# Feed-forward attention on Trainium2: roots, scalings and ties moved to GpSimd, and the transposed maxima moved to the side work's bank

### What does this kernel compute?

```python
# x: (4, 1024, 128)
x = x + attn_a(layernorm(x))   # windowed attention
x = x + ffn(layernorm(x))
x = x + attn_b(layernorm(x))   # causal attention
x = x + ffn(layernorm(x))      # the same feed-forward layer again

def ffn(x):                    # the change acts here
    q, k, v = x @ qw + qb, x @ kw + kb, x @ vw + vb     # 16 query heads, 4 key heads, of 8
    p = softmax(q @ k.T / sqrt(8))                      # over all 1024 keys of the batch
    src = rmsnorm(x + (p @ v) @ ow + ob, norm1_w)       # w * (v * rsqrt(mean(v * v) + 1e-6))
    probs = sigmoid(src @ gate_w)                       # 8 experts
    _, sel = top_k(probs, 2)                            # of equal ones the lower expert first
    w = probs[sel] / (sum(probs[sel]) + 1e-6)           # 0 beyond an expert's capacity
    src = src + sum(w * (gelu(src @ w1[e]) @ w2[e]))    # over the chosen experts e
    return rmsnorm(src, norm2_w)
```

### What does the change do?

The rows' means and roots, with exponent -0.5, are computed by GpSimd, and so are the scaling of the next batch's tokens (`normed_pool`), that of the source rows (`scaled_pool`, two passes), the masking and adding of ties, and the copy of the next values. VectorE's and ScalarE's parts in them are gone, with ScalarE's square roots. VectorE still scales the first batch's tokens in the setup section and the final rows. The source pieces come right after the projections, and the two scaling pieces leave the order unless no batch follows. The transpose of a unit's maxima goes to bank 7, three half steps after the last maxima, and whatever takes bank 7 waits until its last content was read. The ring of maxima banks runs on from unit to unit.

```diff
-            scaled = [("scaled", 0), ("scaled", 1)]
             normed = [("normed", 0), ("normed", 1), ("zt", 0), ("zt", 1)]
             project = [("q", 0), ("q", 1), ("kv", 0), ("kv", 1), ("v", 0), ("high", 0), ("high", 1)]
-            choice = [("source", 0), ("source", 1), ("logits", 0), ("gate", 0), ("gate", 1)]
+            source = [("source", 0), ("source", 1)]
             middle = [("middle", 0), ("middle", 1)]
-            ranks = [("gate", 2), ("gate", 3), ("gate", 4)]
+            choice = [("logits", 0), ("gate", 0), ("gate", 1), ("gate", 2), ("tied", 0), ("gate", 4)]
             weights = [("count", 0), ("gate", 5), ("gate", 6)]
             return ((last + power if tail else []) + (moments if more else []) + [("root", 0)]
-                    + ((normed + project) if more else []) + (scaled if tail else []) + (middle if more else [])
-                    + (choice + ranks + weights if tail else []))
+                    + ((normed + project) if more else [("scaled", 0), ("scaled", 1)]) + (source if tail else [])
+                    + (middle if more else []) + (choice + weights if tail else []))
...
+        def read_by(piece):
+
+            kind, c = piece
+            return {"heads": ("att", c + 1), "turn": ("aT", c + 1), "mix": ("src", c + 1), "source": ("srcT", c + 1),
+                    "logits": ("ex", 1), "zt": (ln_zT, c + 1), "q": ("qf", c + 1), "kv": ("kvf", c + 1), "v": ("vn", 1),
+                    "count": ("pos", 2), "shift": ("lo2", c + 1)}[kind]
+
+        BANKED = ("heads", "turn", "mix", "source", "logits", "zt", "q", "kv", "v", "count", "shift")
+
+        def bank_read(pe, before):
+
+            last = [piece for piece in before if piece and piece[0] in BANKED][-1:]
+            for piece in last:
+                done, value = read_by(piece)
+                pe.wait_ge(F[done] if isinstance(done, str) else done, value)
...
-            elif kind == "root":
-                if tail:
-                    act.wait_ge(F["ss"], NT)
-                    act.activation(sd[:, :], ss[:, :], ACT.Sqrt, scale=1.0 / P, bias=rms_eps).then_inc(F["sd"], 1)
-                if more:
-                    norm_root(act)
...
+        def root_pool(pool, dst, made, ready):
+
+            pool.wait_ge(made, ready)
+            return pool.tensor_tensor(dst, dst, minus_half.to_broadcast(list(dst.shape)), ALU.pow)
+
+        def mean_root_pool(pool):
+            pool.wait_ge(ln_mv, NT)
+            pool.tensor_scalar(rstd[:, :], mv[:, :, 1], LN_EPS, None, ALU.add).then_inc(ln_sd, 1)
+            root_pool(pool, rstd[:, :], ln_sd, 1).then_inc(ln_rs, 1)
+
+        def normed_pool(pool, b):
+            pool.wait_ge(ln_rs, 1)
+            pool.wait_ge(F["zob"], 1)
+            for c in range(2):
+                tiles, shape = slice(4 * c, 4 * c + 4), [P, 4, P]
+                xs = x[:, bass.ds(b * T + c * HALF, HALF)].rearrange("p (j f) -> p j f", f=P)
+                pool.tensor_tensor(z[:, tiles, :], xs, mv[:, tiles, 0:1].to_broadcast(shape),
+                                   ALU.subtract).then_inc(F["cen"], 1)
+                pool.wait_ge(F["cen"], c + 1)
+                pool.tensor_tensor(z[:, tiles, :], z[:, tiles, :], rstd[:, tiles, None].to_broadcast(shape),
+                                   ALU.mult).then_inc(ln_z, 4)
+
+        def scaled_pool(pool):
+            pool.wait_ge(F["ss"], NT)
+            pool.tensor_scalar(rs[:, :], ss[:, :], 1.0 / P, RMS_EPS, ALU.mult, ALU.add).then_inc(F["sd"], 1)
+            root_pool(pool, rs[:, :], F["sd"], 1).then_inc(F["rs"], 1)
+            pool.wait_ge(F["rs"], 1)
+            for c in range(2):
+                tiles, shape = slice(4 * c, 4 * c + 4), [P, 4, P]
+                pool.tensor_tensor(src[:, tiles, :], src[:, tiles, :], rs[:, tiles, None].to_broadcast(shape),
+                                   ALU.mult).then_inc(F["sca"], 1)
+                pool.wait_ge(F["sca"], c + 1)
+                pool.tensor_tensor(src[:, tiles, :], src[:, tiles, :], f_n1[:, None, :].to_broadcast(shape),
+                                   ALU.mult).then_inc(F["nrm"], 4)
+
+        def final_roots_pool(pool):
+            for c in range(2):
+                half = slice(4 * c, 4 * c + 4)
+                pool.wait_ge(F["ss2"], 4 * c + 4)
+                pool.tensor_scalar(rs[:, half], ss[:, half], 1.0 / P, RMS_EPS, ALU.mult, ALU.add).then_inc(F["sd2"], 1)
+                root_pool(pool, rs[:, half], F["sd2"], c + 1).then_inc(F["rs2"], 1)
+
+        def tied_pool(pool):
+            tf, bf = ties[:, :, :].rearrange("p a b -> p (a b)"), beats[:, :, :].rearrange("p a b -> p (a b)")
+            pool.wait_ge(F["sel"], 2)
+            pool.tensor_tensor(tf, tf, lower[:, :], ALU.mult).then_inc(F["sel"], 1)
+            pool.wait_ge(F["sel"], 3)
+            pool.tensor_tensor(bf, bf, tf, ALU.add).then_inc(F["sel"], 1)
...
-            elif kind == "scaled":
+            elif kind == "normed" and first:
                 if c == 0:
-                    dve.wait_ge(F["sd"], 1)
-                    dve.reciprocal(rs[:, :], sd[:, :]).then_inc(F["rs"], 1)
-                dve.wait_ge(F["rs"], 1)
+                    dve.wait_ge(ln_rs, 1)
                 for j in tiles:
-                    dve.scalar_tensor_tensor(src[:, j, :], src[:, j, :], rs[:, j:j + 1], f_n1[:, :], ALU.mult,
-                                             ALU.mult).then_inc(F["nrm"], 1)
-            elif kind == "normed":
-                if c == 0 and not first:
-                    dve.wait_ge(F["zob"], 1)
-                norm_scaled(dve, b, c)
+                    dve.tensor_scalar(z[:, j, :], x_tile(b, j), mv[:, j, 0:1], rstd[:, j:j + 1],
+                                      ALU.subtract, ALU.mult).then_inc(ln_z, 1)
...
-            if k or 2 * n + 1 >= MAX_BANKS:
-                pe.wait_ge(F["mxd"], k * NM + 2 * n + 2 - MAX_BANKS)
-            if n == 0 and k:
-                pe.wait_ge(F["lo2"], k)
+            i = k * NM + 2 * n
+            if i + 1 >= MAX_BANKS:
+                pe.wait_ge(F["mxd"], i + 2 - MAX_BANKS)
             for r in range(2):
                 rows = slice(TILE * r, TILE * r + SHIFT)
-                pe.matmul(PS[:, MAX_AT + (2 * n + r) % MAX_BANKS, :], q_op[rows, 2 * u + p, qt * P:(qt + 1) * P],
+                pe.matmul(PS[:, MAX_AT + (i + r) % MAX_BANKS, :], q_op[rows, 2 * u + p, qt * P:(qt + 1) * P],
                           k_op[rows, u, half * HALF:(half + 1) * HALF], start=True, stop=True).then_inc(F["mx"], 1)
 
         def shift_tensor(pe, k):
             pe.wait_ge(F["m"], k + 1)
-            pe.transpose(PS[0:REP * NT, MAX_AT, 0:P], m_tok[:, :], ident[:, :]).then_inc(F["mt"], 1)
+            pe.transpose(PS[0:REP * NT, 7, 0:P], m_tok[:, :], ident[:, :]).then_inc(F["mt"], 1)
...
-        def shift_vector(dve, u, k):
+        def tokens_vector(dve, k):
             dve.wait_ge(F["mxd"], (k + 1) * NM)
             if k:
                 dve.wait_ge(F["mt"], k)
             dve.tensor_reduce(m_tok[:, :], mpart[:, :].rearrange("p (m k) -> p m k", k=2), AX,
                               ALU.max).then_inc(F["m"], 1)
 
+        def shift_vector(dve, u, k):
             dve.wait_ge(F["mt"], k + 1)
-            dve.tensor_scalar(sh[:, u, 0, :], PS[0:REP * NT, MAX_AT, 0:P], -1.0, None, ALU.mult).then_inc(F["hi2"], 1)
+            dve.tensor_scalar(sh[:, u, 0, :], PS[0:REP * NT, 7, 0:P], -1.0, None, ALU.mult).then_inc(F["hi2"], 1)
             dve.wait_ge(F["hi2"], k + 1)
-            dve.scalar_tensor_tensor(sh[:, u, 1, :], PS[0:REP * NT, MAX_AT, 0:P], -1.0, sh[:, u, 0, :], ALU.mult,
+            dve.scalar_tensor_tensor(sh[:, u, 1, :], PS[0:REP * NT, 7, 0:P], -1.0, sh[:, u, 0, :], ALU.mult,
...
+        LATER = 3
+
         def maxima_plan(more):
 
             units = F_KV if more else F_KV - 1
-            plan, done, ahead = [], 0, 2 * (2 * NP * 4 // AHEAD // 2)
+            plan, done, ahead = [[] for slot in range(2 * NS)], 0, 2 * (2 * NP * 4 // AHEAD // 2)
             for slot in range(2 * NS):
-                now = []
-                if done and done % NP == 0 and plan[-1] and plan[-1][-1] == (done // NP - 1, NP - 1):
-                    now.append((done // NP - 1, None))
                 due = slot * AHEAD // 4 + 1 if slot < ahead // 2 else NP + 1 + (slot - ahead // 2) * PACE // 4
-                while done < min(due, NP * units) and (NP - 1) not in [n for _, n in now]:
-                    now.append(divmod(done, NP))
+                while done < min(due, NP * units):
+                    plan[slot].append(divmod(done, NP))
                     done += 1
-                plan.append(now)
-            assert done == NP * units and plan[-1] == []
+                    if done % NP == 0:
+                        plan[slot].append((done // NP - 1, "tokens"))
+                        plan[slot + LATER].append((done // NP - 1, "shift"))
+            assert done == NP * units
             return plan
...
+            turned = []
+
```

(83 more changed lines are left out.)

### What did one profiled run look like?

One profiled execution on the slowest core, in us unless ns is written; L12 is line 12 of the kernel. 1 busy time (PEld: TensorE's weight loads), 2 busy tenths in 40 slices (PEclk: granted clock), 3 DMA queues, 4 the chain that ended last, 5 costly groups with the idle time before them and its releaser, 6 DMA issues.

```text
span 4015.4 us, 67960 instructions
## 1 busy us (share of the span) xinstructions
PE 3270.4 (81%) x24402; PEld 1877.8 (47%) x24402; DVE 2922.6 (73%) x8469; ACT 1988.8 (50%) x3734; POOL 716.3 (18%) x542
## 2 busy tenths in 40 slices
PE   4676665388888898887999999999478888888887
PEld 4665655122225233255776767777222225234245
DVE  4978988688885867724786867777788894876823
ACT  2323332177774765853333333333178674774762
POOL 3122221100000100000554544454110000000000
PEclk8778887599999999998999999999689999999998
DMA  2010110200010000000000000000200000010000
GB/s 61 1 32 1 32 32 1 62 17 20 2 33 3 14 23 1 2 1 33 1 1 1 1 1 1 1 1 1 61 17 20 1 29 8 5 32 1 2 1 22
DMA packets 65616, 58.10 MB, mean 14 GB/s; under 512 B 15040, under 2 KB 49152, under 8 KB 65280
## 3 DMA queue, kind: packets, MB, share of 16 engines
q1 hardware_dynamic: 65280, 53.78, 5.0%
HBM read 41.03 MB, written 12.19 MB: 13 GB/s over the span
## 4 chain that ended last, share of the span: by engine, by line
PE 56%; DVE 28%; ACT 5%; issue 5%; SPq 2%; DMA 2%; PEld 1%; PEldq 0%; DVEq 0%; another core or an unknown queue 0%; ACTq 0%; POOL 0%; POOLq 0%
DVE mpart L1154 12%; PE ps L1219 8%; PE ps L1338 6%; PE ps L1579 6%; PE ps L1327 6%; PE ps L1607 5%; PE ps L1207 5%; PE ps L1140 5%; DVE work L652 4%; DVE best L649 3%; PE ps L1593 3%; PE ps L1490 3%; ACT probs L1312 2%; PE ps L561 2%; PE ps L1494 1%
## 5 line engine op out<-in xcount | busy, mean ns | idle before, releaser
L1154 DVE TENSOR_REDUCE mpart<-ps 128x1 f32<-128x512 f32 x2048 | 1258.9, 681 | 200.8 <-PE ps L1140 189.5
L1312 ACT ACTIVATE probs<-ps 128x512 f32<-128x512 f32 x2048 | 1112.7, 597 | 363.2 <-PE ps L1207 320.1
L1219 PE MATMUL ps<-probs,v_aug 128*32 128x256 f32 x8192 | 674.2, 402 | 19.5 <-ACT attT L1304 10.6
L1140 PE MATMUL ps<-k_op,q_op 62*128 62x512 bf16 x2048 | 427.9, 414 | 201.8 <-DVE mpart L1154 147.7
L1207 PE MATMUL ps<-q_op,k_op 64*128 64x512 bf16 x2048 | 414.0, 401 | 107.5 <-ACT probs L1312 42.0
L1635 ACT ACTIVATE c_p<-ps,c_shift 128x128 f32<-128x128 f32 (+7 forms) x256 | 190.3, 743 | 529.9 <-DVE c_shift L1679 529.8
L1382 DVE SCALAR_TENSOR_TENSOR src<-ps,wt,src 128x128 f32<-128x128 f32 x512 | 144.1, 344 | 399.9 <-PE ps L1338 399.9
L1207 PEld LDWEIGHTS ps<-q_op,k_op 64*128 64x128 bf16 x2048 | 99.2, 93 | 559.4 <-ACT probs L1312 422.1
L1725 POOL TENSOR_TENSOR c_p<-c_p,c_rec 128x128 f32<-128x128 f32 (+7 forms) x256 | 293.2, 1146 | 265.5 <-DVE c_rec L1686 264.8
L1219 PEld LDWEIGHTS ps<-probs,v_aug 128*32 128x32 f32 x8192 | 165.1, 109 | 320.6 <-issue 240.3
L1607 PEld LDWEIGHTS ps<-c_pT,c_v 128*128 128x128 f32 x2304 | 286.4, 192 | 56.9 <-issue 49.0
(11 more groups left out here) (230 smaller groups left out, 4781.0 us busy)
## 6 DMA issues: line engine op xcount, KB each, us to landing
q_op<-q_dram SPq DMA_DIRECT2D x384, 32.0 KB
v_win<-v_dram SPq DMA_DIRECT2D x32, 320.0 KB, 7.2
q_dram<-q_part SPq DMA_DIRECT2D x24, 256.0 KB, 2.1
k_op<-k_dram SPq DMA_DIRECT2D x64, 48.0 KB
v_dram<-v_tok SPq DMA_DIRECT2D x4, 512.0 KB, 3.5
f_w<-in_L_ffn_w SPq DMA_DIRECT2D x2, 1024.0 KB
k_op<-k_dram SPq DMA_DIRECT2D x64, 32.0 KB
q_op<-sh SPq DMA_DIRECT2D x128, 4.0 KB, 1.8
```

The costliest lines, as they stand in the source:

```text
L1140: pe.matmul(PS[:, MAX_AT + (2 * n + r) % MAX_BANKS, :], q_op[rows, 2 * u + p, qt * P:(qt + 1) * P], k_op[rows, u, half * HALF:(half + 1) * ...
L1154: dve.tensor_reduce(mpart[:, col:col + 1], PS[:, MAX_AT + (2 * n + r) % MAX_BANKS, :], AX, ALU.max).then_inc(F["mxd"], 1)
L1219: ins = pe.matmul(PS[32 * h:32 * h + 32, 6, cols], v_aug[:, kt, u, :], probs[:, g % 2, h, cols], start=(kt == 0 and part == 0), stop=(kt = ...
L1312: act.activation(probs[:, g % 2, h, :], PS[:, i % SCORE_BANKS, :], ACT.Exp, scale=scale).then_inc(F["p"], 1)
```

### How long did it take before?

| what | value |
|---|---|
| time, median of 3 runs | 4029.56 us (4022.46 to 4031.93) |
| the profiled execution | 4017.22 us, span 4015.4 us |
| TensorE (PE) busy | 3270.4 us, 81% |
| VectorE (DVE) busy | 2922.6 us, 73% |
| ScalarE (ACT) busy | 1988.8 us, 50% |
| GpSimd (POOL) busy | 716.3 us, 18% |
| chain that ended last, by engine | PE 56%, DVE 28%, ACT 5%, issue 5% |

### Faster or slower?

The edit saved 1.7% of the run time.

| | before | after |
|---|---|---|
| time, median | 4026.01 us (4021.47 to 4031.93) | 3957.56 us (3952.80 to 3962.56) |
| profiled execution | 4017.22 us | 3962.56 us |
| the eight attention stages, first to last exponential | 1573.4 us | 1498.1 us |
| in them, TensorE's clock granted at half | 79.6 us in 22 stretches | 40.8 us in 10 stretches |
| the two last sections, up to their experts | 26.1, 26.4 us | 33.2, 33.3 us |

The ratio is 0.9829, with a 95% interval of 0.9807 to 0.9851: 68.5 us faster by the medians. The forecast of 3984 us was counted from 4029.56 us, the median of three runs of the kernel before. The stages in the table are read from the start times in the two traces; the half clock is counted from the fifth step of each batch on.

The account below looks back on a forecast made before the run. No engine alone was taken to bound the attention stages: VectorE's row maxima alternate with TensorE's products, and ScalarE's exponentials release banks. 23 + 25 + 12 - 14 = 46 us less gives 3984 us, range 3948 to 4020.

Parts of the forecast that it names:

- the ties: Feed-forward attention: masking of ties leaves VectorE, 2.7 us a block, counted within the 12 us for VectorE in all.
- the ring: Second block's attention: transposed maxima leave the maxima's banks; 19 us idle for 16 turns, two thirds counted, 25 us both blocks.
- VectorE's relief: Both feed-forward blocks: VectorE loses scalings (11.3 us a block) and masking of ties (2.7 us); 12 us counted in all.
- roots off ScalarE: Each batch's attention: two table loads of 1.28 us and the root leave the chain, some 2.9 us; eight stages, about 23 us.
- given back at the ends: Exposed GpSimd work: last batch's scaling and ties, about 3 us a block, and final roots of eight batches; costs 14 us.
- the final roots: Each of eight batches: two dependent GpSimd instructions replace one on ScalarE and a reciprocal, costing an estimated 1 us each.
- the discount to two thirds: Attention turns in both blocks: of 19 us idle for 16 turns, only two thirds counted as gained, 25 us for both.
- The fear that the first turn of a batch would gain little beside a busy side bank: First turn of each batch: it waits for one copy at the side bank and holds up the next piece; no separate size.
- The forecast's rival: Attention: GpSimd stretches VectorE's maxima, its small instructions exceed 1.5 us, and TensorE stalls; 4050 us, chance of slower 0.09.

### Why was the prediction right, and where its terms were off?

The forecast was 3984 us, 46 us less, in a range of 3948 to 4020; the time was 3957.56 us, 68.5 us less. Direction and range held, and the mechanisms named were at work but for the ties. The gains from the ring and from VectorE's relief were forecast too small, and so was the loss; these errors offset each other in part: 60 us of gain were forecast and 75.3 us measured, 14 us of loss were forecast and 19 us measured. The terms as measured come to 56 us; about 12 of the 68.5 us are in none of them.

| term | forecast | shown by |
|---|---|---|
| roots off ScalarE | 23 us | 24.1 us when two table loads a batch were put back |
| maxima's ring unbroken | 25 us | 32.6 us when the transposes were put back into it |
| scalings and ties off VectorE | 12 us | 15.7 us for the scalings; the ties nothing measurable |
| given back at the ends | -14 us | 14 us in the last sections, 5 us for the final roots |

**The main cause** of the gain is that the eight attention stages became 75.3 us shorter, 1498.1 instead of 1573.4 us. The maxima's ring is the largest part (31.2 us of these when undone), the table loads come next (22.6 us), then the scalings (14.6 us): 68.4 us together. About 7 us remain, for the order of the side work, two steps fewer, and for how the parts meet; that was not isolated. (The ring is that of the three PSUM banks through which the row maxima pass to VectorE; a turn is the transpose of the maxima of one of a batch's four units, which before the change went into that ring and stopped it. A batch's attention has 64 steps.)

**Roots.** The forecast read two loads of 1.28 us and the root between them on the chain of waits, and took 2.9 us for each of eight stages. One unused square root on ScalarE in each, and nothing else, lengthened exactly that step by 2.7 to 2.8 us in six of the eight. The Trainium skill, "ScalarE: Activation LUTs", section "What ACT_TABLE_LOAD costs", gives 1283 ns for the load and about as much again for a drain; the trace agrees on the load, 1283 ns, and shows no such drain: root, second load and exponential follow each other within 0.02 us, and the two loads with a root between lengthened the step by 2.7 us, not by twice 2.66 us.

**The ring.** The forecast added the idle time ahead of the transposes and ahead of the products that wait for the shift, 19 us a block, and took two thirds, 12.5 us a block. With the bank, the delay and the running ring undone together the attention stages took 31.2 us more, 15.6 us a block, so the discount to two thirds was the mis-sized step: four fifths came back. The forecast also priced only the waiting, and part of the price is the clock. With the transposes in the ring, TensorE waited three times for 0.74 to 0.78 us within 3 us at a turn; then its granted clock fell to half, two score products took 0.61 instead of 0.39 us, and eight value products 1.08 instead of 0.64 us. The attention stages of that kernel had 71.5 us at half clock, against 40.8 us with the transposes in bank 7. With useless products put in those waits the half clock fell to 10.2 us, and the kernel became about 8 us faster although TensorE did more: 3981.9 against 3990.2 us, by intervals that overlap at their ends; the attention stages took 5.0 us less. The fear that the first turn of a batch would gain little beside a busy side bank was unfounded: that turn gave back 1.5 to 1.9 us in middle batches. It was the second turn, at step 28, that gained only 0.2 us there.

**VectorE's relief.** The forecast's 11.3 us a block are those of the source rows' scaling alone; it left out that of the next batch's tokens, which leaves VectorE too. Of source rows and ties, 33 us in both blocks, it counted 12 us as exposed, about a third. With both scalings back on VectorE in the batches, the token scaling lengthened its two steps by 2.0 us and the source scaling its two by 1.8 to 2.1 us: about 12 and 11 us in all, for 25.7 us of busy time. The attention stages took 14.6 us more, since other steps became shorter. So over half of the scalings' work was exposed in net time, and the tokens' part, about half of it, was missing from the forecast. The ties are the opposite: with them back on VectorE the kernel took 3960.1 us, no difference that can be told from 3957.6 us.

**The price at the ends.** The last sections were forecast 3 us longer each and became 7.1 and 6.9 us longer. GpSimd's four dependent passes of 1.0 to 1.3 us stand alone there, where VectorE's scaling of single tiles had run under the transposes; with the scaling alone put back on VectorE each such section became 3.1 us shorter. The forecast had a pass cost right, half of 2.35 us, and missed that overlap. The ties cost another 1.1 us there (two passes of 1.27 instead of 0.70 us), and the power of 128x8, 1.64 us, stands in place of a 0.31 us root. The final roots cost 0.6 us a batch instead of the estimated 1 us, for which the forecast had no row.

**The way to be slower.** The forecast's rival, 4050 us, was that GpSimd stretches VectorE's maxima and its small instructions take over 1.5 us, so that TensorE stalls. The power of 128x8 did take 1.64 us, but the maxima took 679 ns each after and 681 ns before, and TensorE's longer waits for GpSimd in these blocks, 16.4 us in all, stand at the transposes of the two last sections only.

By the traces the terms close: 75.3 us of gain, less 14 and 5 us, is 56 us, and the profiled pair differs by 54.7 us. The medians differ by 68.5 us. The 14 us between lie in where each profiled execution fell among its kernel's runs: that of the kernel after 5.0 us above its median, that of the kernel before 8.8 us below. The first part can be placed. Up to the first attention stage the six kernels of the experiments run the same program as the kernel after. Its profile took 803.4 us there and theirs 792.1 to 799.1 us (that of the kernel before 799.6 us), and TensorE was at half clock for 405 us of it, in theirs for 357 to 388 us. So a slower start of that one execution, by 4 to 11 us, accounts for its 5.0 us; for the 8.8 us no stage can be named.

### What carries over to other kernels?

A step that makes TensorE wait several times within a few microseconds can cost twice: the waits themselves, and the products behind them at half clock, which a column of idle time does not show; look at the duration of identical products just behind the wait. Nor is a column of idle time the price: 19 us a block stood there, and 15.6 us came back, the clock's part included. List every piece of work that leaves an engine before counting how much of it is exposed: here one of two scalings was left out. A slower engine is a good place for side work only where something else fills the time: scaling on GpSimd gained about 15 us inside the steps and lost 6 us where nothing ran beside it. Undo the parts of a combined change one by one and read them step by step: parts of a few microseconds stand out there that are lost in medians which scatter by 10 us.

### What did the runs show of the hardware?

- On GpSimd the power with exponent -0.5 took 1.01 us for 128x4 and 1.64 us for 128x8, so its time grows with the columns even at this size; the linear instruction ahead of it took 0.20 to 0.24 us.
- A GpSimd tensor by tensor instruction of 128x512 took 1.27 us with a second operand that varies along the tile (L1004) and 1.04 us where one value per row and tile is broadcast (L1001).
- With GpSimd busier by 134 us, VectorE's maxima did not slow down: 679 ns each after, 681 ns before.
- At one turn the granted clock fell to half behind three waits of 0.74 to 0.78 us; TensorE had been busy for 1.71 of 4 us, and no single wait was long. With products in such waits the half clock of the attention stages fell from 71.5 to 10.2 us.
- A table load on ScalarE took 1283 ns, and the instruction behind it started within 0.02 us.
